# First input transfers of an eight-core attention kernel, cut across two chunks: tokens with one weight block, then the rest

### What is the reference?

```python
Q = x @ Wq + bq                      # x:   (16, 256, 512)
K = ctx @ Wk + bk                    # ctx: (16, 256, 512)
V = ctx @ Wv + bv
attn = softmax(einsum('bqe,bke->bqk', Q, K), axis=-1)
out  = einsum('bqk,bke->bqe', attn, V) + x
```

### Which lines change?

The first two chunks are read as 256 rows, and partition p takes rows 2p and 2p+1, the first into chunk 0 and the second into chunk 1. x and Wq lie in the same rows of the array, so the sum over both chunks has the same terms. Since rows 2p and 2p+1 lie behind each other in memory, a cut can be made anywhere in the pair. The first transfer takes 640 columns of row 2p (Wq block 0 and the tokens, 2,560 bytes a partition, 320 KB). The second takes the other 384 columns of row 2p and all of row 2p+1 (5,632 bytes a partition, 704 KB). Chunks 2 and 3 stay as they were.

Work on Wq blocks 1 to 3 of chunk 0 now waits for the second transfer. TensorE does the three matmuls of block 0 of chunk 0 ahead of the loop, and the other nine of that chunk in the loop. VectorE casts Wq block 1 of chunk 0 after the low part of chunk 0's first columns. There are 13 random warm-ups in place of 16.

```diff
-NOISY_WARMUPS = 16
+NOISY_WARMUPS = 13
...
-            for c in range(DC):
+            pairs = xT_Wq[0:2].rearrange("c p w -> (c p) w").rearrange("(p t) w -> p (t w)", t=2)
+            first_two = xq_raw[:, 0:2, :].rearrange("p c w -> p (c w)")
+            sp.dma_start(first_two[:, 0:MIDDLE], pairs[:, 0:MIDDLE]).then_inc(xq_loaded[0], 16)
+            sp.dma_start(first_two[:, MIDDLE:], pairs[:, MIDDLE:]).then_inc(xq_loaded[1], 16)
+            for c in range(2, DC):
                 sp.dma_start(xq_raw[:, c, :], xT_Wq[c]).then_inc(xq_loaded[c], 16)
...
             for c, first, last in xq_act:
-                act.wait_ge(xq_loaded[c], 16)
+                act.wait_ge(xq_loaded[1 if c == 0 and first == SECOND else c], 16)
                 hi_of(xq_hi[:, c, first:last], xq_raw[:, c, first:last], xq_hi_done)
...
             for c in range(DC):
                 if c < 2:
                     dve.wait_ge(xq_loaded[c], 16)
-                    for first, last in ((QUARTER, MIDDLE), (MIDDLE, SECOND)):
-                        nc.vector.tensor_copy(xq_hi[:, c, first:last], xq_raw[:, c, first:last]).then_inc(xq_hi_dve_done, 1)
+                    nc.vector.tensor_copy(xq_hi[:, c, QUARTER:MIDDLE], xq_raw[:, c, QUARTER:MIDDLE]).then_inc(xq_hi_dve_done, 1)
+                if c == 1:
+                    nc.vector.tensor_copy(xq_hi[:, 1, MIDDLE:SECOND], xq_raw[:, 1, MIDDLE:SECOND]).then_inc(xq_hi_dve_done, 1)
...
                 lo_of(xq_lo[:, c, 0:MIDDLE], xq_raw[:, c, 0:MIDDLE], xq_hi[:, c, 0:MIDDLE], xq_lo_done)
+                if c == 0:
+                    dve.wait_ge(xq_loaded[1], 16)
+                    nc.vector.tensor_copy(xq_hi[:, 0, MIDDLE:SECOND], xq_raw[:, 0, MIDDLE:SECOND]).then_inc(xq_hi_dve_done, 1)
...
+            pe.wait_ge(xq_hi_done, first_hi_at[0][0])
+            pe.wait_ge(xq_hi_dve_done, first_hi_at[0][1])
+            nc.tensor.matmul(q_bank[0][:, :], xq_hi[:, 0, weights(0)], xq_hi[:, 0, tokens], start=True, stop=False)
+            pe.wait_ge(xq_lo_done, 1)
+            nc.tensor.matmul(q_bank[0][:, :], xq_hi[:, 0, weights(0)], xq_lo[:, 0, tokens], start=False, stop=False)
+            nc.tensor.matmul(q_bank[0][:, :], xq_lo[:, 0, weights(0)], xq_hi[:, 0, tokens], start=False, stop=False)
+
             for c in range(DC - 1):
-                tiles = range(DC)
+                tiles = range(1 if c == 0 else 0, DC)
```

### What did one profiled run look like?

One profiled execution on the slowest core, in us unless ns is written; L12 is line 12 of the kernel. 1 busy time (PEld: TensorE's weight loads), 2 busy tenths in 40 slices (PEclk: granted clock), 3 DMA queues, 4 the chain that ended last, 5 costly groups with the idle time before them and its releaser, 6 DMA issues.

```text
span 53.4 us, 763 instructions; the slowest of 8 cores (52.4 to 53.4 us)
## 1 busy us (share of the span) xinstructions
PE 49.4 (93%) x272; PEld 42.8 (80%) x272; DVE 36.3 (68%) x59; ACT 28.1 (53%) x51; POOL 17.6 (33%) x18
## 2 busy tenths in 40 slices
PE   4999799988999999999999999999999999999910
PEld 3799488847878888888889988889999999888900
DVE  0300769109998989803999999999920769996830
ACT  4500514077829996007899995925918597400000
POOL 4000000000000000547999384183999079100000
PEclk9999999999999999999999999999999999999999
DMA  0389896999999898999200000000000000002764
GB/s 0 71 313 273 193 279 193 272 320 377 307 328 288 328 301 146 126 317 377 113 0 0 0 0 0 6 0 0 0 0 12 0 0 0 0 0 107 285 243 150
DMA packets 2579, 7.65 MB, mean 143 GB/s; under 512 B 400, under 2 KB 656, under 8 KB 2448
## 3 DMA queue, kind: packets, MB, share of 16 engines
q1 hardware_dynamic: 2576, 7.61, 48.0%
HBM read 6.56 MB, written 1.05 MB: 142 GB/s over the span
## 4 chain that ended last, share of the span: by engine, by line
PE 73%; DMA 18%; ACT 2%; SPq 1%; DVE 1%; issue 1%; DVEq 0%
PE bank L461 19%; DMA xq_raw<-in_xT_Wq_dram 18%; PE bank L470 7%; PE bank L405 7%; PE bank L404 7%; PE bank L406 7%; PE bank L448 5%; PE bank L447 5%; PE bank L444 5%; PE bank L472 4%; PE bank L426 2%; ACT xq_hi L191 2%; PE bank L432 2%; PE bank L429 2%; PE bank L480 2%; SPq L135 1%
## 5 line engine op out<-in xcount | busy, mean ns | idle before, releaser
L282 DVE TENSOR_TENSOR xq_lo<-xq_raw,xq_hi 128x512 fp32r<-128x512 f32 (+2 forms) x14 | 11.6, 859 | 2.7 <-ACT xq_hi L191 2.5
L191 ACT CAST xq_hi<-xq_raw 128x512 fp32r<-128x512 f32 (+2 forms) x14 | 8.1, 619 | 7.9 <-DMA xq_raw<-in_xT_Wq_dram 7.9
L157 POOL TENSOR_TENSOR xq_raw<-xq_raw,ck_raw 128x512 f32<-128x512 f32 x1 | 1.3, 1287 | 20.5 <-DVE xq_raw L317 20.5
L470 PE MATMUL bank<-k_both,q_hi 128*128 128x512 f32 x16 | 5.7, 399 | 0.0
L282 DVE TENSOR_TENSOR ck_lo<-ck_raw,ck_hi 128x1024 fp32r<-128x1024 f32 x4 | 4.8, 1224 | 0.4 <-ACT ck_hi L191 0.4
L191 ACT CAST ck_hi<-ck_raw 128x1024 fp32r<-128x1024 f32 x4 | 4.1, 1050 | 1.2 <-DMA ck_raw<-in_cT_Wk_dram 1.2
L448 PE MATMUL bank<-ck_hi,ck_lo 128*128 128x512 f32 x12 | 4.7, 390 | 0.0
L447 PE MATMUL bank<-ck_lo,ck_hi 128*128 128x512 f32 x12 | 4.7, 390 | 0.0
L472 PE MATMUL bank<-k_both,q_lo 128*128 128x256 f32 x16 | 4.5, 281 | 0.0
L163 POOL TENSOR_TENSOR x_bv<-x_rows,bv_rows 128x512 f32<-128x512 f32 x3 | 4.3, 1438 | 0.0
L426 PE MATMUL bank<-xq_hi 128*128 128x512 f32 x12 | 3.4, 408 | 0.7 <-DVE xq_hi L296 0.4
(11 more groups left out here) (90 smaller groups left out, 132.5 us busy)
## 6 DMA issues: line engine op xcount, KB each, us to landing
xq_raw<-in_xT_Wq_dram SPq DMA_DIRECT2D x4, 512.0 KB, 8.0
ck_raw<-in_cT_Wk_dram SPq DMA_DIRECT2D x4, 512.0 KB, 11.9
wv_raw<-in_Wv_dram SPq DMA_DIRECT2D x1, 1024.0 KB, 18.0
x_rows<-in_x_dram SPq DMA_DIRECT2D x1, 1024.0 KB, 19.7
out_dram<-out_rows SPq DMA_DIRECT2D x3, 256.0 KB, 2.1
bv_rows<-in_bv_dram SPq DMA_DIRECT2D x1, 256.0 KB, 17.7
out_dram<-out_rows SPq DMA_DIRECT2D x2, 128.0 KB, 2.0
bqk_col<-in_bqk_dram SPq DMA_DIRECT2D x1, 4.0 KB, 9.8
```

The source lines that it names most:

```text
L191: nc.scalar.copy(hi, raw).then_inc(done, 1)
L282: nc.vector.tensor_tensor(lo, raw, hi.bitcast(F32), ALU.subtract).then_inc(done, 1)
L470: nc.tensor.matmul(s_bank[k][:, :], q_hi[:, c, cols(k)], k_both[:, :, c, keys], start=c == 0, stop=False, skip_group_check=True)
```

### How fast was the old version?

| what | value |
|---|---|
| median of 3 runs | 54.92 us (54.6 to 55.35) |
| time of the profiled execution | 55.0 us |
| its span, slowest core (core 6) | 53.4 us (cores 52.4 to 53.4) |
| PE busy | 49.4 us, 93% of the span |
| DVE busy | 36.3 us, 68% |
| ACT busy | 28.1 us, 53% |
| DMA of `xq_raw` in the chain that ended last | 18% of the span |

### What was expected?

The input stream, then TensorE, was taken to bound the kernel. Waiting for the second transfer would move the slowest chunk 2 start from 12.16 to about 13.1 us, losing some 0.9 us: 55.8 us, range 54.9 to 57.2.

### What happened to the run time?

The kernel now needs 8.4% more time.

| what | before | after |
|---|---|---|
| median | 54.83 us (54.6 to 56.48, 6 runs) | 59.42 us (59.22 to 60.19, 6 runs) |
| ratio, with its 95% interval | 1 | 1.0843 (1.0743 to 1.0942) |
| spans of the eight cores in the profiled runs | 52.4 to 53.4 us | 55.2 to 57.8 us |
| second transfer landed, median core and last core | 7.50 and 8.30 us | 8.83 and 9.36 us |

The kernel is 4.6 us slower, where 55.8 us was forecast. The landings are read from the first cast that each one sets free; a core's cast of the second transfer starts as soon as it is there.

A forecast was written before the change was run, and what follows sets the result against it.

The forecast's parts named there:

- the first term: Chunks 0 and 1: 21 matmuls wait for the second transfer, so the slowest chunk 2 start moves from 12.16 to about 13.1 us.
- no change beyond 2%: Whole kernel: time within 2% of before, chance 0.54; slower by over 2% had 0.42, faster by over 2% 0.04.
- the start of chunk 2 sets the time: TensorE on the slowest core: from chunk 2, at 12.16 us before, its work runs on to the end.
- I count nothing for the clock.: TensorE between the three early matmuls and the rest: idle for about 2 us, with no slower clock priced in.
- I expect it where chunk 1 landed.: Second transfer, last byte at 1,024 KB of the queue: lands at 7.86 us on core 6, 8.30 on core 2.
- should land perhaps 1 us earlier: First transfer, chunk 0's tokens and one weight block: 320 KB instead of 512, landing perhaps 1 us before 5.62 us.
- The shorter warm-up: TensorE before chunk 0: three fewer warm-ups of 0.236 us each let it use the earlier first landing.
- 0.15 us from the second landing to the first matmul behind it: Small cast after the second transfer: adds 0.15 us before the other 21 matmuls, which take 4.8 us.
- about 13.1: Slowest start of chunk 2 after the change, in us, from 12.16; the kernel loses some 0.9 us.
- Its way to the faster side: 5,632-byte runs speed the stream: second transfer by about 6.5 us, chunk 2 at 11.4, time 54.2; faster by over 2%, 0.04.

### Why was the prediction wrong?

The forecast was 55.8 us, slower by about 0.9 us; the kernel took 59.42, slower by 4.6. The direction and the first term were right, though no change beyond 2% was held the likeliest. Two terms were missing.

The main cause of the 4.6 us is that most of the early matmuls were made to wait for a second transfer, that this transfer, and on three of the eight cores the first one too, landed later than before because they read memory with gaps, and that TensorE stood idle in these waits and then ran at half its rate. By separate runs about 2.1 us go to the low rate, about 1.4 us to the reading with gaps, and about 1.3 us to the waiting that is left; 4.8 together, as near to 4.6 as such runs allow.

- **Right: the start of chunk 2 sets the time, and the wait for the second transfer delays it.** The prediction said that what moves the start of chunk 2 moves the end. On core 6 that start moved from 12.16 to 16.55 us and the span from 53.4 to 57.7. It said that only 3 of the 24 matmuls of chunks 0 and 1 can run on the small first transfer and the other 21 have to wait. With 30 warm-ups, which keep TensorE at its full rate, and the same bytes laid out so that both transfers read without gaps, the kernel was still slower than before by a ratio of 1.0236, some 1.3 us, against the 0.9 forecast. Some of that is the 30 warm-ups themselves: on core 0 they and the early matmuls ran until 8.4 us, and the second transfer had landed at 7.20.

- **Wrong: "I count nothing for the clock."** This is the largest part of the missing time. The prediction saw TensorE idle for about 2 us and priced that at zero. In the changed kernel the nine matmuls behind the second transfer took 0.43 us each, not 0.23, on the cores that ended last, and some of the nine did on every core; on core 0 the granted clock read 0.50 from 8 to 14 us, behind 2.26 us without a matmul. With 40 warm-ups in place of 13, up to 8.6 us, the clock was 1.000 on all eight cores and the time fell from 59.4 to 57.4 us: about 2.1 us. The Trainium skill, in "TensorE: Matmul & The Clock Gate", section "HAM oscillation — how this bites in real kernels", describes this shape: too little matmul work ahead of a wait for a transfer, so that the next piece starts at 1.2 GHz. The trace agrees on core 6 of the changed kernel with 16 warm-ups, with 2.88 us of idle time between full-rate warm-ups and matmuls at 0.43 us; on core 7 of that run the full rate outlasted 2.46 us without a matmul.

- **Wrong: "I expect it where chunk 1 landed."** The second transfer ends at the same byte of the queue as chunk 1 did, but it landed at 8.83 us in the median core instead of 7.50, and at 9.36 in the last instead of 8.30. The prediction took the stream's rate as given, while the change also altered the addresses: each of the two transfers now reads a part of every 8,192 bytes and skips the rest. With 30 warm-ups in both, the same pieces laid out unbroken brought the landing from 8.53 to 7.33 us and the time from 57.34 to 55.96 us: 1.4 us for the gaps. Why gaps slow the stream was not tried. The Trainium skill, in "DMA: Bandwidth & Descriptors", section "Latency and other measured facts", reports copies between HBM tensors that slow down at certain large distances between rows, measured from 512 KiB up, and advises padding or laying tiles out contiguously. Here the distance was 8 KiB, and the contiguous layout brought the 1.2 us back.

- **Wrong: the first transfer "should land perhaps 1 us earlier".** With gaps it landed at 4.01 to 7.67 us on the eight cores, against 4.26 to 5.85 for the larger one of before. Without gaps, and with 30 warm-ups, it came at 3.64 to 4.30. So on three cores of the changed kernel, one of the two longest among them, TensorE stood idle ahead of the early matmuls, for up to 3.07 us, and not only behind them as the prediction had it.

- **The shorter warm-up was counted as a gain and may be a risk.** The kernel before with 13 warm-ups took 54.62 to 57.81 us. In the longest of these runs, on one core, ten warm-ups ran at the low rate, the matmuls followed 1.8 us after them, and the next twelve took 0.43 us or more. With 16 warm-ups a late first transfer had the same effect in another run, so four runs don't give the three warm-ups a price. They aren't the main cause: with 16 put back into the changed kernel it took 59.18 us.

- **Smaller slips.** The prediction allowed 0.15 us from the second landing to the first matmul behind it, and that took 0.37 us on cores 0 and 2. Its own 13.2 us for core 2 became "about 13.1" in the next sentence. Its way to the faster side started chunk 2 at 11.4 us on every core, but chunk 2's own transfer had let it start at 12.16 at the earliest on core 6, so that way needed this transfer to come earlier too.

How the loss divides depends on the order in which the causes are taken away. The layout without gaps was not run with 13 warm-ups, so it is not shown how much of the low rate would be left with it. The starts of chunk 2 on the core where it came last tell the same as the times: 12.16 us before, 13.20 with 30 warm-ups and no gaps, 14.19 with 30 and gaps, 16.66 in the changed kernel.

### What carries over to other kernels?

A smaller first transfer helps only as far as it carries enough work to bridge the time to the next one; count the work that each landing sets free, not the bytes. When idle time appears ahead of matmuls, price the matmuls behind it at the low rate too (here 0.20 us more for each 512 columns, and 1.9 us for the nine on core 0). When a cut changes the addresses that a transfer reads, its rate may change: price that too, and let the host lay each piece out unbroken: the queue's byte count alone doesn't tell when it lands.

### What did the runs show of the hardware that was not expected?

The granted clock and the matmul's own duration don't always tell the same. On core 6 of the changed kernel the column read 1.00 throughout, while nine matmuls took 0.43 us each, the same as on core 0 where it read 0.50. On core 6 the warm-ups had run at the low rate too (ten in 2.33 us). In these rows the duration of a matmul of known size told the rate where the column didn't. And 320 KB read with gaps landed later than 512 KB read without: 7.67 us against 5.62 on the same core.
